# Moving two early loads to ScalarE's queue and reordering the banks of the key products in a gated cross-attention block

**Profile.** One profiled execution on the slowest core, in us unless ns is written; L12 is line 12 of the kernel. 1 busy time (PEld: TensorE's weight loads), 2 busy tenths in 40 slices (PEclk: granted clock), 3 DMA queues, 4 the chain that ended last, 5 costly groups with the idle time before them and its releaser, 6 DMA issues.

```text
span 173.9 us, 3530 instructions; the slowest of 8 cores (172.8 to 173.9 us)
## 1 busy us (share of the span) xinstructions
PE 165.8 (95%) x1312; PEld 141.0 (81%) x1312; DVE 107.1 (62%) x260; ACT 108.7 (62%) x237; POOL 72.4 (42%) x90
## 2 busy tenths in 40 slices
PE   6599999999999999999999899999999999999983
PEld 6468879967777777788767679869999999999982
DVE  2499663532766554355484584536899898985552
ACT  3183998355987697876465574555866867734340
POOL 2077857802798869999263333148000000000000
PEclk9999999999999999999999999999999999999999
DMA  3899260068004910000000000089999000000001
GB/s 67 256 312 303 41 229 0 0 189 326 0 0 127 339 48 0 4 0 0 0 4 0 4 2 0 0 270 291 294 314 357 10 4 0 0 4 0 4 0 53
DMA packets 3969, 16.74 MB, mean 96 GB/s; under 512 B 582, under 2 KB 1390, under 8 KB 3184
## 3 DMA queue, kind: packets, MB, share of 16 engines
q1 hardware_dynamic: 3942, 16.50, 30.1%
q10 hardware_dynamic: 10, 0.02, 0.1%
HBM read 16.29 MB, written 0.23 MB: 95 GB/s over the span
## 4 chain that ended last, share of the span: by engine, by line
PE 90%; DMA 3%; ACT 2%; DVE 2%; issue 1%; SPq 0%
PE bank L424 18%; PE bank L425 17%; PE bank L426 17%; PE bank L560 8%; PE bank L603 8%; PE bank L577 8%; PE bank L476 4%; PE bank L485 4%; PE bank L468 4%; DMA ctx_raw<-in_ctx 3%; PE bank L439 1%; PE bank L768 1%; PE bank L766 1%; SPq L376 0%; PE bank L718 0%
## 5 line engine op out<-in xcount | busy, mean ns | idle before, releaser
L1122 DVE TENSOR_REDUCE nmax<-bank 112x1 f32<-112x487 f32 x32 | 19.8, 660 | 20.0 <-PE bank L560 19.9
L1443 POOL TENSOR_SCALAR prob<-prob,rinv 112x487 f32<-112x487 f32 x32 | 21.7, 694 | 23.7 <-DVE rinv L1129 23.7
L857 ACT ACTIVATE prob<-bank,nmax 112x487 f32<-112x487 f32 x32 | 21.1, 664 | 12.3 <-DVE nmax L1122 12.3
L425 PE MATMUL bank<-xnT_h,w_l 128*128 128x224 f32 (+1 forms) x94 | 25.7, 274 | 0.0
L426 PE MATMUL bank<-xnT_l,w_h 128*128 128x224 f32 (+1 forms) x94 | 25.7, 273 | 0.0
L424 PE MATMUL bank<-xnT_h,w_h 128*128 128x224 f32 (+1 forms) x94 | 25.7, 273 | 0.0
L1478 POOL TENSOR_TENSOR w_l<-raw,w_h 128x360 fp32r<-128x360 f32 x24 | 22.4, 966 | 5.3 <-ACT w_h L885 5.3
L1002 ACT ACTIVATE sl<-bank 128x224 f32<-128x224 f32 (+1 forms) x26 | 9.3, 356 | 17.3 <-PE bank L426 17.1
L426 PEld LDWEIGHTS bank<-xnT_l,w_h 128*128 128x128 f32 (+1 forms) x94 | 17.9, 190 | 0.0
L424 PEld LDWEIGHTS bank<-xnT_h,w_h 128*128 128x128 f32 (+1 forms) x94 | 17.8, 189 | 0.0
L425 PEld LDWEIGHTS bank<-xnT_h,w_l 128*128 128x128 f32 (+1 forms) x94 | 17.8, 189 | 0.0
(11 more groups left out here) (150 smaller groups left out, 411.8 us busy)
## 6 DMA issues: line engine op xcount, KB each, us to landing
raw<-in_experts SPq DMA_DIRECT2D x5, 1392.0 KB, 8.8
raw<-in_experts SPq DMA_DIRECT2D x5, 768.0 KB, 10.8
wq<-in_wq SPq DMA_DIRECT2D x1, 1024.0 KB, 10.6
raw<-in_wv SPq DMA_DIRECT2D x2, 512.0 KB, 11.4
raw<-in_wo SPq DMA_DIRECT2D x2, 512.0 KB, 6.1
raw<-in_wk SPq DMA_DIRECT2D x3, 256.0 KB, 5.7
ctx_raw<-in_ctx SPq DMA_DIRECT2D x3, 120.0 KB, 2.3
ctx_raw<-in_ctx SPq DMA_DIRECT2D x1, 360.0 KB
```

The source lines that it names most:

```text
L425: pe.matmul(out_ap, s_lo, m_hi, start=False, stop=False)
L857: act.activation(prob[:, n % 4, 0:SK], score_banks(b, j)[u][0:L, 0:SK], ACT.Exp, bias=nmax[:, n:n + 1], accum_out=rsum[:, n:n + 1]).then_i ...
L1122: dve.tensor_reduce(nmax[:, n:n + 1], score_banks(b, j)[u][0:L, 0:SK], AX.X, ALU.max, negate=True).then_inc(maxed, 1)
L1443: pool.tensor_scalar(prob[:, n % 4, 0:SK], prob[:, n % 4, 0:SK], rinv[:, n:n + 1], 1.0, ALU.mult, ALU.mult).then_inc(normed, 1)
```

**Timings so far.**

| what | value |
|---|---|
| time, median of 3 runs | 175.92 us (175.3 to 176.52) |
| the profiled execution's own time | 175.71 us |
| its span on the slowest core | 173.9 us (172.8 to 173.9 over the cores) |
| TensorE busy | 165.8 us, 95% of the span |
| VectorE, ScalarE, GpSimd busy | 62%, 62%, 42% |
| TensorE's share of the chain that ended last | 90% |
| DMA's share of that chain | 3%, on ctx_raw<-in_ctx |

**Computes.**

```python
def xattn(x, latents, Wq, Wkv, Wo, ln1_w, ln1_b, ln2_w, ln2_b):
    xn = layernorm(x, ln1_w, ln1_b)          # the context, 375 rows
    ln = layernorm(latents, ln2_w, ln2_b)    # 112 rows
    q = ln @ Wq
    k, v = split(concatenate([xn, ln], -2) @ Wkv, 2, -1)
    q, k, v = heads(q), heads(k), heads(v)
    w = softmax((q * scale) @ (k * scale).T)
    return (w @ v) @ Wo
x = x + tanh(g_xattn) * xattn(ctx, layernorm(x), ...)
x = x + tanh(g_ffn) * ffn(layernorm(x), ...)   # a shared expert and 4 routed ones, top 2
```

**Patch.** The third row of the first context and `wk_first` are issued by ScalarE instead of SyncE, ahead of ScalarE's first activation (and the load of its function table). One of the 13 leading matmuls goes. Keys j = 2, 3 of batch 0 go to `bT` instead of `bS`, j = 4, 5 to `bS` instead of `bO`, `bM`; the waits follow: the transposes of the second context, which write `bT`, wait for `k_lo_done` 4, and the first two value products, which write `bS`, wait for `k_lo_done` 5 and 6 instead of 3 and 4.

```diff
-WARM = (13, 3)
+WARM = (12, 3)
...
         def k_bank(b, j):
             if b == 0:
-                return (bank[4:6] + bS + bank[6:8])[j % 6]
+                return (bank[4:6] + bT + bS)[j % 6]
             return bank[4 + (j % 2 if j < HP else 0)]
...
-            for r in range(CT):
+            for r in range(CT - 1):
                 sp.dma_start(ctx_raw[0:SR - ODD, 0, r, :],
...
             load_x(0)
-            sp.dma_start(raw0[:, 0:LINE + C * PART], Wk_first).then_inc(wk_in[0], 16)
             load_keys(1)
...
             def turn_rows(b):
 
+                if b == 1:
+                    pe.wait_ge(k_lo_done, 4)
...
                 if b == 0 and j >= 6:
                     pe.wait_ge(k_lo_done, j - 5)
-                elif b == 0 and j >= 2:
+                elif b == 0 and j >= 4:
-                    pe.wait_ge(val_act if j in (2, 5) else val_dve, 1)
+                    pe.wait_ge(val_act if j == 4 else val_dve, 1)
...
-                if b == 0 and n % KT < 2:
-                    pe.wait_ge(k_lo_done, n + 3 if n < KT else n + 1)
+                if b == 0 and n < 2:
+                    pe.wait_ge(k_lo_done, n + 5)
+                elif b == 0 and n % KT < 2:
+                    pe.wait_ge(kv_lo_pool, 1)
...
             act.dma_start(ctx_raw[SR - ODD:SR, 0, :, :], ctx_in[0, CT * (SR - ODD):CT * SR, :]
                           .rearrange("(p r) d -> p r d", r=CT)).then_inc(ctx_loaded[0], 16)
+            act.dma_start(ctx_raw[0:SR - ODD, 0, CT - 1, :],
+                          ctx_in[0, 0:CT * (SR - ODD), :].rearrange("(p r) d -> p r d", r=CT)
+                          [:, CT - 1, :]).then_inc(ctx_row[CT - 1], 16)
+            act.dma_start(raw0[:, 0:LINE + C * PART], Wk_first).then_inc(wk_in[0], 16)
             act.wait_ge(const_set, 8)
```

**After the run.** The kernel now needs 1.1% more time.

The changed kernel is slower: its time is 1.0113 times that of before, with a 95% interval of 1.0065 to 1.0162, where 174.8 us out of 175.9 were forecast. The times behind this ratio are 177.22, 177.49 and 178.32 us, beside 175.29 to 176.52 for before. The plain median of all six executions, 187.25 us, is no measure of it: in half of them some cores had a mean granted clock near 0.84 (0.829 to 0.838) and spans of 194 to 195 us, and the comparison leaves these out.

What follows compares the result with a forecast made beforehand. The prediction took TensorE to carry the chain, its start gain later capped by the second context's transposes: 0.9 us from the value weights plus 0.17 of slack, about 1.1 of 175.9, giving 174.8 us, within 173.6 to 176.0.

Steps and rivals of the forecast that it cites:

- the third context row would come sooner: Kernel start: on ScalarE's queue the third row is ready near 4 us, where VectorE got it at 6.57.
- wk_first is the next limit: Kernel start: after the third row, wk_first, landing at 7.54, limits next; the start moves up 1.5 to 2 us.
- wk_first would land 0.5 to 1 us earlier: Start: issued about 1 us sooner but sharing DMA engines, 0.5 to 1 us earlier, with about 1 us of slack.
- My strongest way to the other side: Loads: shared DMA engines land wk_first about 1.3 us later, value weights no earlier, new bank waits bite; about 176.5 us.
- the dropped matmul adds nothing: Leading matmuls at the start: having one less of them was given no effect on the time.
- the second context's transposes, with their new wait, follow the value weights: Second context: transposes wait for the fourth key rest, behind ScalarE's value-weight split; gain beyond 0.17 us is the value weights'.
- the sum of the three terms: Before the second context's transposes: split 1.06 us, key's copy 0.56 and its rest 0.65, from 17.73 to 19.96.
- the slack of 0.17: Second context's transposes: fourth key rest done at 19.96, weight loads begin at 20.13, so 0.17 us of gain survives.
- the value weights' gain: Value weights' transfer, waited for until 17.73 us: about 0.9 us forward through earlier filling of the queues.
- fill the first slices: DMA queues: 67 and 256 GB/s in the first two slices, against 312 in the third, leave room to fill earlier.
- the other bank waits have slack enough: Rearranged banks: waits other than the second context's transposes have more slack than that one's 0.17 us, or as much.

**Why the prediction was wrong.**

The main cause of the measured 1.13% is the move of the two loads: wk_first, on ScalarE's queue, runs beside x and makes the latents land later, TensorE waits for them ahead of its first transposes, and in that wait its clock falls to 1.2 GHz. With the two loads moved, one leading matmul less and the old banks, the kernel took 1.0105 times its time before (1.0081 to 1.0129), as much as the whole change (1.0113). With wk_first alone put back behind x it took 174.98 us beside 175.08, in the one execution without cores near a clock of 0.84.

- That the third context row would come sooner: right, with the size too large. I had it ready near 4 us; VectorE used it at 5.02 on the slowest core, instead of 6.57.
- That wk_first is the next limit, so the start moves up by 1.5 to 2 us: this is the step that failed. I never priced x. Before, x was in use at 7.13 us, straight behind the third row's work, so the profile showed no wait for it, and I took a transfer that shows no wait for one that is early. It had landed at 6.7 us, 0.14 us after VectorE took up the row. Even unchanged it would have let the start move by some 0.4 us only (7.13 less 6.7). After, it landed at 8.1, and the transposes started at 9.18 instead of 8.25: 0.93 us later, not 1.5 to 2 sooner. VectorE's program also puts x's statistics ahead of the context's reciprocal, so a late x holds up work that does not need it; with that order turned round the context's transposes began at 5.97 to 7.22 us, but the key products, which need the latents too, only at 9.28 to 10.45.
- That wk_first would land 0.5 to 1 us earlier: wrong. Over the eight cores it landed at 7.0 to 8.3 us, beside 7.2 to 8.5 before, though issued 0.8 to 1.3 us sooner; on the slowest core of each it was 8.3 beside 7.54. My strongest way to the other side named the shared DMA engines, but with wk_first as the victim (1.3 us later, 176.5 us). The sharing was right; x was the victim that counted.
- That the dropped matmul adds nothing: right, 1.0009 (0.9991 to 1.0028) alone. But I did not price the clock. On five of eight cores it fell to the lower level, which cost 0.8 to 2.1 us on each. With 18 leading matmuls instead of 12, which left TensorE idle for 0.95 us at most, the clock did not fall to that level on any core of the profile, and the kernel took 176.03 us in the one execution without cores near 0.84.
- That the second context's transposes, with their new wait, follow the value weights: the mechanism is right. In the changed kernel the late start hides it, and TensorE shows no wait from 18 to 40 us. With the banks alone changed it shows: from the start of the value weights' split at 17.44 us to the transposes at 19.72 is 2.28 us, where I had 2.27 as the sum of the three terms (1.06, 0.56 and 0.65; from 17.73 they make 20.00, and the 19.96 that I wrote is the end of the rest in the trace, by which the slack of 0.17 stands). What I had too large is the value weights' gain: they were in use 0.15, 0.42 and 0.82 us earlier on the three cores whose clock held (17.52, 16.98 and 16.91, beside 17.67, 17.40 and 17.73), where I had 0.9. The transfers did not fill the first slices as I had it: the first two moved 102 and 228 GB/s, beside 67 and 256 before.
- That the other bank waits have slack enough and the banks cost nothing: not so as a whole. In the changed kernel, where the clock held, the work behind the transposes took 165.2 us instead of 165.45 to 165.65 on most cores. But with the banks alone changed the 0.28 us that they save between the key products came back as a wait of 0.26 and 0.39 us at the second context's transposes on two cores, and the cores at full clock took a median of 173.3 us beside 173.2. In all six executions of that kernel two to six cores also had a mean clock near 0.84, and it took 194.35 to 195.27 us. The 1.13% leave this out; why it comes so often with these banks is open.

The second queue added no rate here: in the slice from 4.4 to 8.8 us, where x and wk_first were both under way, the core moved 228 GB/s after, beside 256 from 4.35 to 8.7 before. The Trainium skill, DMA: Bandwidth & Descriptors, section on queues, rings and completion order, says that each DMA engine goes round-robin between the queues that have work for it, a packet at a time. By that rule x, behind two context rows on SyncE's queue, shares the engines with 288 KB of wk_first; the trace agrees, with 6.5 us to landing instead of 4.3 on the slowest cores (5.1 to 6.5 over the eight, beside 3.6 to 4.3).

**What to carry to other kernels.**

Before moving a load to a second queue, list every transfer that the next step needs and when each one lands, also those that show no wait because they hide behind the one you move; the last of them is the new limit, and here the second queue took its bandwidth from exactly these. A late load ahead of TensorE is paid twice when the clock falls in the idle time (0.93 and 2.1 us here), so read the granted clock of that stretch on every core and fill the wait with matmuls if it cannot be taken away. Time each part of a compound change alone, in several executions: here one part held the 1%, and the other, which looked harmless, gave nothing at full clock and came with a granted clock near 0.84 in each of its six executions.

**What the runs showed of the hardware.**

The length of the idle time alone does not tell when the clock falls to 1.2 GHz. Core 6 of before was idle for 2.05 us, from 6.20 to 8.25, and kept 2.4 GHz, and so did core 0 of the kernel with x's statistics moved, idle for 2.78 us up to 9.55; core 5 of the changed kernel was idle for 2.04, from 6.65 to 8.69, and fell; core 1 of it fell after 1.60, core 4 not after 1.48.

There is another granted clock, 0.81. It did not follow an idle time: in the three profiles that have it, it began between 13.7 and 15.3 us, while TensorE was working, and it was still there at 170 us. With the banks alone rearranged it came on two to six of the eight cores in each of the six executions; these cores took 192 to 194 us, the others 173 to 175. Work without a break does not bring it by itself: with the banks alone rearranged, core 0 had worked without a break since 9.78 us and stayed at 1.00, while core 4, without a break since 9.64, fell. The Trainium skill, TensorE: Matmul & The Clock Gate, Part 1, tells of a peak-current limiter that takes a whole die to 13/16 of the clock once three of its cores run dense matmuls. The level agrees (13/16 is 0.8125). The reach does not: in one execution of the changed kernel cores 4 and 5 were at 0.838 and cores 6 and 7 of the same die at 1.00, and in every execution that had it, it took cores by pairs (0 and 1, 2 and 3, 4 and 5, 6 and 7). What decides which pairs it takes is open, and so is why 26 executions of the kernel of before, with TensorE busy for 95% of the span or more on all eight cores, never met it.
